# GpSimd's normalisation of the attention probabilities as two per-partition scalar products

## The diff under test

The product over both row tiles of a head, with the reciprocals broadcast along the row as a second tensor, becomes one product for each row tile, with the reciprocal as a scalar per partition. The second of them signals. Values, buffers, order and waits stay.

```diff
             def normalise(b, g, hl):
 
                 pool.wait_ge(inv_ready.sem, inv_ready.at(b, 0, HG * g + hl + 1))
-                weights = probs[:, hl, :, :]
-                nc.gpsimd.tensor_tensor(weights, weights, inv_sum[:, hl, :].unsqueeze(2).to_broadcast([P, NT, T]),
-                                        ALU.mult).then_inc(probs_ready.sem, 1)
+                for t in range(NT):
+                    weights = probs[:, hl, t, :]
+                    last = nc.gpsimd.tensor_scalar(weights, weights, inv_sum[:, hl, t:t + 1], None, ALU.mult)
+                last.then_inc(probs_ready.sem, 1)
```

## What the kernel has to compute

```python
attn = jax.nn.softmax(jnp.einsum('bhqd,bhkd->bhqk', q, k) * scale, axis=-1)   # self-attention
out = jnp.einsum('bhqk,bhkd->bhqd', attn, v)
...
attn = jax.nn.softmax(dots, axis=-1)                                          # cross-attention
out = jnp.einsum('bhnm,bhmd->bhnd', attn, v)
```

## Where the time went without the edit

| | |
|---|---|
| time, median of 3 runs | 459.54 us (459.01 to 460.69) |
| span of the profiled execution, slowest core | 457.2 us (cores 454.5 to 457.2) |
| TensorE matmul busy | 443.0 us, 97% |
| VectorE busy | 338.1 us, 74% |
| ScalarE busy | 276.6 us, 61% |
| GpSimd busy | 173.0 us, 38% |
| GpSimd's products of the probabilities | 131.3 us, 128 of 1043 ns |

### Profiler output for the unedited kernel

One profiled execution on the slowest core, in us unless ns is written; L12 is line 12 of the kernel. 1 busy time (PEld: TensorE's weight loads), 2 busy tenths in 40 slices (PEclk: granted clock), 3 DMA queues, 4 the chain that ended last, 5 costly groups with the idle time before them and its releaser, 6 DMA issues.

```text
span 457.2 us, 9896 instructions; the slowest of 8 cores (454.5 to 457.2 us)
## 1 busy us (share of the span) xinstructions
PE 443.0 (97%) x3600; PEld 384.1 (84%) x3600; DVE 338.1 (74%) x1034; ACT 276.6 (61%) x813; POOL 173.0 (38%) x175
## 2 busy tenths in 40 slices
PE   7999989899999999999999999999999999999996
PEld 6978869698888978989888887899988887898775
DVE  4989746778998766767788777667778858665477
ACT  3587754888765651677666661677665582577710
POOL 1775500443464530334454530334445440343300
PEclk9999989999999999999999999999999999999999
DMA  7974140000000000010000000000000000000000
GB/s 161 335 206 115 60 116 24 24 1 24 1 3 0 13 2 0 3 47 25 2 1 1 13 1 1 1 25 23 25 1 1 2 12 2 0 2 1 1 25 23
DMA packets 13633, 15.18 MB, mean 33 GB/s; under 512 B 1968, under 2 KB 11024, under 8 KB 13584
## 3 DMA queue, kind: packets, MB, share of 16 engines
q1 hardware_dynamic: 13584, 14.54, 11.3%
HBM read 13.48 MB, written 1.05 MB: 32 GB/s over the span
## 4 chain that ended last, share of the span: by engine, by line
PE 73%; DVE 14%; ACT 7%; issue 4%; POOL 1%; DMA 1%; POOLq 0%; SPq 0%; DVEq 0%; ACTq 0%
PE unit_ps L654 16%; PE oT_ps L880 12%; PE head_ps L852 11%; PE head_ps L864 9%; PE wo_ps L903 8%; PE unit_ps L637 8%; PE unit_ps L664 4%; ACT probs L1019 3%; DVE swap L1207 2%; DVE norm L1110 1%; DVE x L1298 1%; DVE rope L1208 1%; ACT pT L1010 1%; DVE probs L1178 1%; PE wo_ps L637 1%
## 5 line engine op out<-in xcount | busy, mean ns | idle before, releaser
L1556 POOL TENSOR_TENSOR probs<-probs,inv_sum 128x512 f32<-128x512 f32 x128 | 131.3, 1043 | 175.6 <-DVE inv_sum L1163 174.8
L1010 ACT ACTIVATE pT<-head_ps 128x512 f32<-128x512 f32 x128 | 67.5, 601 | 39.5 <-PE head_ps L864 39.4
L1019 ACT ACTIVATE probs<-probs,neg_max 128x256 f32<-128x256 f32 x128 | 63.4, 497 | 29.0 <-DVE probs L1178 29.0
L1019 ACT ACTIVATE probs<-head_ps,neg_max 128x256 f32<-128x256 f32 x128 | 58.9, 480 | 19.2 <-DVE neg_max L1171 19.2
L880 PE MATMUL oT_ps<-pT,v_sb 128*64 128x256 f32 x512 | 63.5, 390 | 1.9 <-ACT pT L1010 1.9
L864 PE MATMUL head_ps<-ident,probs 128*128 128x128 f32 x512 | 62.7, 273 | 1.5 <-POOL probs L1556 1.5
L1178 DVE TENSOR_SCALAR_CACHE_REDUCE probs<-head_ps,mask_add 128x256 f32<-128x256 f32 x128 | 54.0, 477 | 8.7 <-PE head_ps L852 8.6
L864 PEld LDWEIGHTS head_ps<-ident,probs 128*128 128x128 f32 x512 | 56.8, 141 | 3.5 <-POOL probs L1556 2.9
L880 PEld LDWEIGHTS oT_ps<-pT,v_sb 128*64 128x64 f32 x512 | 34.2, 137 | 24.3 <-issue 7.8
L654 PE MATMUL unit_ps<-xs_hi,w_lo 128*128 128x256 f32 x180 | 53.9, 299 | 0.2
L654 PE MATMUL unit_ps<-xs_lo,w_hi 128*128 128x256 f32 x180 | 50.8, 282 | 0.0
(11 more groups left out here) (226 smaller groups left out, 1120.7 us busy)
## 6 DMA issues: line engine op xcount, KB each, us to landing
landing<-dram_we SPq DMA_DIRECT2D x8, 256.0 KB, 3.6
landing<-dram_ckv SPq DMA_DIRECT2D x7, 256.0 KB, 8.2
landing<-dram_so SPq DMA_DIRECT2D x4, 256.0 KB, 8.3
landing<-dram_cq SPq DMA_DIRECT2D x4, 256.0 KB, 7.8
landing<-dram_co SPq DMA_DIRECT2D x4, 256.0 KB, 6.4
xn<-dram_ctx SPq DMA_DIRECT2D x4, 256.0 KB, 4.1
x_in<-dram_x SPq DMA_DIRECT2D x3, 256.0 KB, 2.7
layer_out<-x SPq DMA_DIRECT2D x3, 256.0 KB, 2.2
```

What stands on the lines that cost most here:

```text
L1010: nc.scalar.activation(flat(pT[:, hl, :, :]), head_ps[hl][:], ACT.Copy).then_inc(pT_ready.sem, 1)
L1019: last = nc.scalar.activation(dst, src, ACT.Exp, bias=neg_max[:, hl, t:t + 1], scale=1.0 if g < NG else -1.0, accum_out=row_sum[:, hl, t:t ...
L1556: nc.gpsimd.tensor_tensor(weights, weights, inv_sum[:, hl, :].unsqueeze(2).to_broadcast([P, NT, T]), ALU.mult).then_inc(probs_ready.sem, 1)
```

## Timing with the edit

The edit cost 16.2% of the run time.

| | before | changed |
|---|---|---|
| time, median | 459.84 us (8 runs) | 535.58 us (8 runs) |
| ratio | | 1.162, interval 1.159 to 1.165 |
| span of the profiled execution | 457.2 us | 530.7 us |
| TensorE busy | 443.0 us | 464.5 us |
| TensorE not busy | 14.2 us | 66.2 us |

The changed kernel is 16% slower. The medians take in one run of the kernel before (512.62 us) and two of the changed one (547.57 and 536.47) in which one die was slower at a lower granted clock; such runs are left out of the ratios and of the times of the experiments (two of 494.1 and 496.8 us in the third). The instructions of the other engines are the same; on GpSimd 128 products became 256.

A forecast was written before the change was run, and what follows sets the result against it. TensorE was taken to bound the kernel, with GpSimd off the path; 459.5 us less 1.5 from shortened waits for the probabilities gave 458.0 us, range 455.0 to 462.5, the rest of GpSimd's gain falling in its idle time.

The forecast's parts named there:

- TensorE bounded the kernel, with GpSimd off the path: From 145 to 240 us TensorE is busy 94.66 of 95 us; GpSimd holds 1% of the chain of waits.
- The price of the new product: Each half 0.31 to 0.49 us, a head 0.62 to 0.97 us instead of 1.04; likeliest gain 0.25 us.
- the rival: Products at 0.65 us each end four-head groups 1 us later; half a microsecond in 15 groups, about 466 us; slower 0.18.
- reading one tensor instead of two makes GpSimd faster: GpSimd's half-size products, reading one tensor, were priced between the fills and the one-input select, 0.84 to 1.5 ns a column.
- The gain expected from a lighter load on shared memory: Memory shared by GpSimd and VectorE: a lighter load may add a few tenths of a microsecond of gain.

The follow-up runs named there:

- the third: Against the kernel before: one per-partition product of 128x512 a head, with the first row tile's reciprocal for both tiles; 486.5 us, in one run.

## Review

### Why the prediction was wrong

The main cause of the measured outcome: a GpSimd product with a per-partition scalar over 128x256 takes 927 ns in the median, so a head costs 1.85 us instead of 1.04, and four heads of that stand in a loop that had room for about 0.4 us more per head. That GpSimd time alone makes the loss was shown by keeping the old product and adding an unrelated instruction of 0.85 us ahead of each: 534.4 us, ratio 1.163 against 1.162 for the change, and within some 2 us of it at like clocks.

- **That TensorE bounded the kernel, with GpSimd off the path,** was right for the kernel before. It is true of a kernel only as long as the engine off the path stays inside its slack. GpSimd went from 1% to 40% of the chain.
- **The price of the new product was the step that failed.** The prediction put a half at 0.31 to 0.49 us, from a fill (0.84 ns a column) and a one-input select (1.5 ns a column), and a head at 0.62 to 0.97 us. Measured were 0.93 us a half and 1.85 us a head, about twice the upper bound. Even the rival in it, 0.65 us a half, was too cheap. The rows that it used were of other instructions, and one of them, the fill, reads nothing. By the medians, the 0.81 us that a head gained divide as follows: 0.19 for issuing two instead of one (two-tensor halves of 613 ns against one of 1040), 0.43 for the columns (2.50 against 1.67 ns, 512 of them), and 0.20 for the higher fixed price of the form, of which 0.15 is the fetch of the scalar (854 ns with a constant, 927 with the scalar from memory; that the constant's price per column is the same was not measured).
- **That reading one tensor instead of two makes GpSimd faster** was the assumption under that price, and it is false here: one per-partition product of 128x512 took 1.57 us, one of two tensors with a broadcast operand 1.04. The Trainium skill, "GPSIMD Engine Reference", section "Engine selection", points the way of that assumption: it has GpSimd about twice as slow as VectorE for two inputs and roughly at line rate for one. For this operation on this chip the measurement decides against it: VectorE's subtraction and product of 128x256 with two scalars took 440 ns in the same trace, GpSimd's 959 in the mean. Where the Trainium skill, "GPSIMD Engine Reference", section "Elementwise — side-by-side cycle accounting", gives 2.6 cycles an element for two tensors, by estimate 2.2 ns at the 1.2 GHz that it states, the trace agrees for full tensors: sums of 128x512 and 128x256 took 1293 and 732 ns, 2.19 ns a column. A broadcast second operand was cheaper, 1.67 ns.
- **The rival named the right mechanism and sized it too small.** The prediction's way to a slower kernel was that dearer products end each group of heads about 1 us later, use up 0.5 us of slack and cost half a microsecond in some 15 groups. That slack was misread, from the end of the last head's product (164.33 us) to the start of the group's transposes (164.80): the transposes wait head by head, and those of the last head start three quarters of 1.91 us later, some 1.9 us behind its product. By the length of a sequence, told below, the slack was 1.7 us a group, and the new products cost 1.6 us in each of its 8 groups in the mean. In a self-attention group the loop now takes 13.0 us (GpSimd 7.7, the rest 5.3) against TensorE's own 11.5, so 1.5 us are lost; and the loop closes on itself, because the next group's scores follow the last transposes, so the delay comes in round after round. In all, by the profiled spans, 73.5 us came: 52.0 as time in which TensorE was not busy (66.2 less 14.2), 21.5 as longer matmul time (464.5 less 443.0).
- **The clock was left out.** TensorE's granted clock fell at times in the changed kernel: right after a wait of 1.27 us for the probabilities it was 0.55 for the stretch from 158.3 to 160.9 us, near the lower level of 1.2 GHz, and twelve projection matmuls took 2.4 us instead of 1.4. The profiled core had 0.968 in the mean against 0.996 before. It is not the main cause: at full clock a whole sequence took 119.30 us instead of 106.25, and four such sequences would make 52 of the 73.5 us. That is an estimate; the other 21 came elsewhere, where the granted clock was as low as 0.92 (from 60 to 145 us). Nor is all of the longer matmul time the clock's, as 2.2 us of it came in that one sequence at full clock (108.0 against 105.8). That the idle time brought the lower clock about, and how much the clock cost, was not isolated; within one run of the kernel with the unrelated instruction cores at 0.98 and 0.91 were some 9 us apart.
- **The gain expected from a lighter load on shared memory** was not isolated. Some of VectorE's instructions became shorter (the rotary key sum went from 749 to 695 ns, the norms' products from 546 to 440 and from 1032 to 495), others longer (a gate product from 287 to 420, the splitting of expert weights from 681 to 848). Its busy time stayed at 338 us.

The time follows the GpSimd time per head, but not in proportion: 1.04, 1.23, 1.57, 1.71 and 1.85 us gave 459.8, 462.8, 486.5, 494.9 and 535.6 us. In this order they are the old product, two halves of it, one per-partition product of both row tiles, two with a constant for the reciprocal, and the change. The slack explains most of it. At full clock one whole sequence, 8 groups, took 106.25, 106.26, 110.23, 112.45 and 119.30 us in these five kernels. GpSimd's products for one sequence (a quarter of their busy time) had grown over the first by 4.5, 17.4, 20.2 and 27.2 us, and the sequence by 0.0, 4.0, 6.2 and 13.1. So 13 to 14 us a sequence stay hidden in the three slowest, 1.7 us a group or 0.4 a head, and nearly all beyond that is paid: from the constant to the reciprocal as the scalar, 7.0 us more of GpSimd made the sequence 6.9 us longer. That is also most of the large last step, from 494.9 to 535.6 us: by the profiled spans it is 37.6 us, and four sequences would make 27 of them. In the rest the clock has a part, with a mean of 0.968 instead of 0.990; how large a part stays open.

### What to carry to other kernels

Price an instruction by a row of the same operation on the same engine, never by its neighbours' columns: on GpSimd a per-partition scalar product cost 2.5 ns a column and 0.29 us besides, a broadcast two-tensor product 1.7 ns and 0.19. If no such row exists, say that the price is unknown and make the range as wide as the consequence. And for an engine off the path work out its loop, from its own instruction round to itself, and compare it with the bounding engine's round: here 9.4 against 11.5 us left room of half a microsecond a head by estimate, 0.4 as measured, and what goes beyond that is paid in every round.

### What the runs showed of the hardware that was not expected

- GpSimd's product with a per-partition scalar is slower than its two-tensor product with a broadcast operand: 1567 against 1040 ns for 128x512, 927 against 613 for 128x256.
- The scalar from memory costs 73 ns more than a constant (927 against 854 ns).
- A power of 128x3 takes 851 ns, next to 700 for 128x2 and 550 for 128x1: 150 ns a column.
- A broadcast operand on GpSimd is cheaper than a full one: 1040 ns against 1293 for the sum of two full tensors.
- VectorE's product of a norm in 128x256 took 1032 ns in the mean before and 495 after. The Trainium skill, "SBUF — State Buffer", section "Who interferes with whom", says that VectorE's `tensor_scalar` can hold the port that it shares with GpSimd and that one then blocks the other. The two means would fit that; no run here isolated it. GpSimd's longest half does not fit it: it took 1863 ns from 41.1 us on, and VectorE then ran no `tensor_scalar` but a sum and splits that read two tensors.
